# Second attention of a four-layer kernel: rebuilt with scores that have the keys on the partitions

### What does this kernel compute?

```python
def proj(x, W, bias):
    y = x @ W.T + bias
    y = y.reshape(b, s, H, dk, M)            # H=16, dk=8, M=4
    return jnp.transpose(y, (0, 2, 1, 3, 4))
...
def interfere(x):
    return x + 0.1 * amp[0] * jnp.einsum('bhsdi,hij->bhsdj', x, interference)
qh, kh, vh = (interfere(qh), interfere(kh), interfere(vh))
scores = jnp.einsum('bhqdm,bhkdm->bhqkm', qh, kh) / math.sqrt(dk)
weights = jax.nn.softmax(scores, axis=3)
out = jnp.einsum('bhqkm,bhkdm->bhqdm', weights, vh)
out = jnp.transpose(out, (0, 2, 1, 3, 4)).reshape(b, s, dm)
return out @ Wo.T + bo
```

### What was edited?

The second attention gets a function of its own, written out over 32 steps (chunk, token block) of two beats each; a beat holds two heads (eight channels). Scores are computed twice. The first time they have the queries on the partitions, one pass of the high parts, with stationary and moving data on 32 partitions (one head); VectorE takes the row maximum of two banks (128 x 1024) in one instruction. The maxima of a step are turned by TensorE, spread into m_rows by VectorE, and enter the second scores, which have the keys on the partitions, as one more product with a row of ones after the three passes. ScalarE then takes one exponential of two banks, and its result is already the stationary side of the product with the values: ScalarE makes its high part, GpSimd its low part, and the transposes of probabilities and VectorE's low part are gone. The masked copies for one step are made by eight DMAs, which write each channel's partitions into buffers that were set to zero once. The values of all four chunks are made before the first step instead of in each chunk. The first weights are made between the blocks of the norm.

```diff
+def mixed_head_attention(nc, c, d):
...
+    MIX, DV = 4, 8
...
+    AHEAD, PV_LAG, SUM_LAG, TURN_LAG, OUT_LAG = 3, 2, 4, 5, 6
...
+    KEYS, QUERIES = 4, 3
...
+        kn, qn = sb("kn", [P, 2, TOK], F32R), sb("qn", [P, 2, TOK], F32R)
...
+        pT = pair("pT", [P, 3, 2, HALF], F16)
+        m_rows = sb("m_rows", [P, 2, HALF], F32R)
+        qm = sb("qm", [P, QUERIES, 2, MIX, P], F32R)
+        km = sb("km", [P, KEYS, MIX, P], F32R)
...
+        v_aug, v_rest = sb("v_aug", [P, B, G * PAIRS, VW], BF16), sb("v_rest", [P, 2, D])
...
+        minus_max = sb("minus_max", [P, 2, P])
+        ones_row = sb("ones_row", [P, P], F32R)
...
+        S, ST, OB, TB, OUT, PJ = c.bank[0:2], c.bank[2:4], c.bank[4], c.bank[5], c.bank[6], c.bank[7]
...
+        EARLY = c.bank[4:8]
...
+        early = ["fb", "wv0", "wv1", "wv2", "wv3", "wk", "wq", "k0", "k1", "v0", "q0", "v1", "q1"] + [f"v{b}" for b in range(2, B)]
...
+        AFTER_NORM = early[7:]
...
+            def lay_keys(T):
+                g, b = divmod(T, B)
...
+                if T >= KEYS:
+                    sp.wait_ge(s_full, 4 * (T - KEYS + 1))
+                for m in range(MIX):
+                    sp.dma_start(fp(km[m::MIX, T % KEYS, m, :]), fp(kn[m::MIX, 0, tokens(b)])).then_inc(keys_landed[T % KEYS], 16)
+            def lay_queries(T):
+                g, b = divmod(T, B)
...
+                if T >= QUERIES:
+                    sp.wait_ge(st_full, 4 * (T - QUERIES + 1))
+                for m in range(MIX):
+                    sp.dma_start(fp(qm[m::MIX, T % QUERIES, :, m, :]), fp(qn[m::MIX, :, tokens(b)])).then_inc(queries_landed[T % QUERIES], 16)
...
+            for T in range(STEPS):
+                lay_queries(T)
+                if T + 2 < STEPS:
+                    lay_keys(T + 2)
...
+            for b in range(B):
+                rest = v_rest[:, b % 2, :].rearrange("p (h e) -> p h e", e=DV)
+                one = c.ones[:, 0:1].unsqueeze(2).broadcast_to([P, G * PAIRS, DV])
+                pool.wait_ge(early_free, early_tile(f"v{b}") + 1)
+                nc.gpsimd.tensor_tensor(v_aug[:, b, :, DV:2 * DV], rest, one, ALU.mult).then_inc(v2_ready, 1)
+                pool.wait_ge(v2_ready, b + 1)
+                nc.gpsimd.tensor_tensor(v_aug[:, b, :, 2 * DV:3 * DV], rest, v_aug[:, b, :, DV:2 * DV], ALU.subtract).then_inc(v3_ready, 1)
+                nc.gpsimd.tensor_tensor(c.x[:, b, :], c.x[:, b, :], out_bias[:, :], ALU.add).then_inc(bias_added, 1)
+            for h in range(BEATS):
+                pool.wait_ge(p_high, h + 1)
+                nc.gpsimd.tensor_tensor(pT[1][:, h % 3, :, :], prob[:, h % 2, :, :], pT[0][:, h % 3, :, :], ALU.subtract).then_inc(p_low, 1)
+                if h % 16 == 12 and h // 16 + 1 < G:
+                    split_wo(h // 16 + 1)
...
+                elif name[0] == "v":
+                    b = int(name[1])
+                    if b == 0:
+                        pe.wait_ge(early_free, early_tile("wv3") + 1)
+                    for k in range(KC):
+                        ins = split_passes(nc, bank[:, :], [x[:, k, tokens(b)] for x in c.ctxT], [x[:, k, :] for x in wv], k == 0, k == KC - 1)
+                    ins.then_inc(early_full, 1)
...
+            def scores(h):
+                T, j = divmod(h, 2)
+                b = T % B
+                if j == 0:
+                    pe.wait_ge(keys_landed[T % KEYS], 64 * (T // KEYS + 1))
+                if h:
+                    pe.wait_ge(max_ready, h)
+                else:
+                    pe.wait_ge(norm.low, B)
+                for u in range(2):
+                    rows = slice(32 * (2 * j + u), 32 * (2 * j + u + 1))
+                    nc.tensor.matmul(S[u][:, :].rearrange("p (m t) -> p m t", m=MIX), qn[rows, 0, tokens(b)], km[rows, T % KEYS, :, :],
+                                     start=True, stop=True).then_inc(s_full, 1)
+            def turned_scores(h):
+                T, j = divmod(h, 2)
+                b = T % B
+                if h:
+                    pe.wait_ge(p_ready, h)
+                if j == 0:
+                    pe.wait_ge(queries_landed[T % QUERIES], 64 * (T // QUERIES + 1))
+                for n, (x, y) in enumerate(PASSES):
+                    for u in range(2):
+                        rows = slice(32 * (2 * j + u), 32 * (2 * j + u + 1))
+                        nc.tensor.matmul(ST[u][:, :].rearrange("p (m t) -> p m t", m=MIX), kn[rows, x, tokens(b)],
+                                         qm[rows, T % QUERIES, y, :, :], start=n == 0, stop=False)
+                if j == 0:
+                    pe.wait_ge(m_ready, T + 1)
...
+                for u in range(2):
+                    rows = slice(32 * (2 * j + u), 32 * (2 * j + u + 1))
+                    nc.tensor.matmul(ST[u][:, :], ones_row[rows, :], m_rows[rows, T % 2, :], start=False, stop=True).then_inc(st_full, 1)
+            def values(h):
+                T, j = divmod(h, 2)
+                g, b = divmod(T, B)
+                pe.wait_ge(p_low, h + 1)
+                if j == 0 and T:
+                    pe.wait_ge(o_step, 2 * T)
...
+                for u in range(2):
+                    for m in range(MIX):
+                        head = (2 * j + u) * MIX + m
+                        out = OB[:, head * VW:(head + 1) * VW]
+                        for part in range(2):
+                            ins = nc.tensor.matmul(out, pT[part][:, h % 3, u, m * P:(m + 1) * P], v_aug[:, b, g * PAIRS + head, :],
+                                                   start=part == 0, stop=part == 1)
+                ins.then_inc(pv_done, 1)
...
+            for beat in range(-AHEAD, BEATS + OUT_LAG + 1):
+                if 0 <= beat < BEATS:
+                    turned_scores(beat)
+                if 0 <= beat - PV_LAG < BEATS:
+                    values(beat - PV_LAG)
+                if 0 <= beat + AHEAD < BEATS:
+                    scores(beat + AHEAD)
+                if beat % 2:
+                    T = (beat + 1) // 2
+                    if 0 <= T < STEPS:
+                        pe.wait_ge(max_ready, 2 * T + 2)
...
+                        before = (beat - 1 - OUT_LAG) // 2 + 1
+                        if before > 0:
+                            pe.wait_ge(x_added, before)
+                        if T:
+                            pe.wait_ge(m_ready, T)
+                        nc.tensor.transpose(OUT[:, 0:P], minus_max[:, T % 2, :], c.ident).then_inc(turned_max, 1)
+                    T = (beat - TURN_LAG) // 2
+                    if 0 <= T < STEPS:
+                        pe.wait_ge(o_ready, T + 1)
+                        if T:
+                            pe.wait_ge(oT_low, T)
+                        nc.tensor.transpose(TB[:, 0:P], o_sb[:, T % 2, :], c.ident).then_inc(o_turned, 1)
+                else:
+                    T = (beat - OUT_LAG) // 2
+                    if 0 <= T < STEPS:
+                        g = T // B
+                        pe.wait_ge(oT_low, T + 1)
+                        pe.wait_ge(m_ready, min(beat // 2 + 1, STEPS))
+                        if T:
+                            pe.wait_ge(x_added, T)
+                        if T % B == 0:
+                            pe.wait_ge(wo_split, g + 1)
+                        split_passes(nc, OUT[:, :], [x[:, T % 2, :] for x in oT], [x[:, g % 2, :] for x in wo], True, True).then_inc(out_full, 1)
+                g, r = chunk_of(beat), beat % 16
+                if beat >= 0 and g < G and r in PASS_AT:
+                    name = PASS_AT[r]
+                    ks = range(KC)
+                    if name[0] != "w":
+                        n = [x for x in sorted(PASS_AT) if PASS_AT[x] == name].index(r)
+                        ks = ((0,), (1, 2), (3,))[n]
...
+            for beat in range(-AHEAD, BEATS + OUT_LAG + 1):
+                if 0 <= beat < BEATS:
+                    act.wait_ge(st_full, 2 * beat + 2)
+                    if beat >= 2:
+                        act.wait_ge(p_low, beat - 1)
+                    nc.scalar.activation(prob[:, beat % 2, :, :], ST_PAIR, ACT.Exp).then_inc(p_ready, 1)
...
+                if 0 <= beat < BEATS:
+                    act.wait_ge(p_ready, beat + 1)
+                    if beat >= 3:
+                        act.wait_ge(pv_done, beat - 2)
+                    nc.scalar.copy(pT[0][:, beat % 3, :, :], prob[:, beat % 2, :, :]).then_inc(p_high, 1)
...
+                    if b >= 2:
+                        dve.wait_ge(v3_ready, b - 1)
+                    nc.vector.tensor_tensor(v_rest[:, b % 2, :].rearrange("p (h e) -> p h e", e=DV),
+                                            bank[:, :].rearrange("p (h e) -> p h e", e=DV), v_aug[:, b, :, 0:DV],
+                                            ALU.subtract).then_inc(early_free, 1)
...
+            for beat in range(-AHEAD, BEATS + OUT_LAG + 1):
+                T = (beat - SUM_LAG) // 2
+                if beat % 2 == 0 and 0 <= T < STEPS:
+                    r = T % 2
```

(71 more changed lines are left out.)

284 lines of the change are left out of this document (added).

### What did one profiled run look like?

One profiled execution on the slowest core, in us unless ns is written; L12 is line 12 of the kernel. 1 busy time (PEld: TensorE's weight loads), 2 busy tenths in 40 slices (PEclk: granted clock), 3 DMA queues, 4 the chain that ended last, 5 costly groups with the idle time before them and its releaser, 6 DMA issues. The chain is left out here.

```text
span 1713.9 us, 28207 instructions
## 1 busy us (share of the span) xinstructions
PE 1496.6 (87%) x9626; PEld 1245.1 (73%) x9626; DVE 1067.4 (62%) x2141; ACT 859.8 (50%) x2808; POOL 692.0 (40%) x697
## 2 busy tenths in 40 slices
PE   5888787889898986877999888999999999999966
PEld 5766666778787865666777677878788787878755
DVE  6788875686868686466666646364645455554654
ACT  5666622676767673025454245464545545363531
POOL 2211040734444424044444257373736465554520
PEclk9999988999999996967999989999999999999997
DMA  3000011000000001013323011010001010101001
GB/s 133 13 14 7 1 44 48 9 19 8 20 7 2 2 1 44 17 43 108 110 73 110 0 64 38 25 37 24 37 24 61 0 61 0 61 12 49 1 13 50
DMA packets 18002, 59.60 MB, mean 35 GB/s; under 512 B 3072, under 2 KB 3328, under 8 KB 15616
## 3 DMA queue, kind: packets, MB, share of 16 engines
q1 hardware_dynamic: 17920, 58.52, 10.3%
HBM read 56.41 MB, written 2.10 MB: 34 GB/s over the span
## 5 line engine op out<-in xcount | busy, mean ns | idle before, releaser
L727 ACT ACTIVATE a_prob<-bank,a_minus_max 128x128 f32<-128x128 f32 x768 | 220.9, 380 | 65.1 <-DVE a_minus_max L839 63.9
L839 DVE TENSOR_REDUCE a_minus_max<-bank 128x4 f32<-128x512 f32 x192 | 130.6, 680 | 69.1 <-PE bank L49 69.0
L1797 ACT ACTIVATE a_prob<-a_prob,a_minus_max 128x128 f32<-128x128 f32 x256 | 99.8, 391 | 123.7 <-DVE a_minus_max L1868 123.1
L49 PE MATMUL bank<-a_wo_hi,a_oT_hi 128*128 128x512 f32 x320 | 136.5, 426 | 25.9 <-DVE a_oT_lo L1874 18.1
L855 DVE TENSOR_TENSOR a_pT_lo<-bank,a_pT_hi 128x512 f16<-128x512 f32 x192 | 131.3, 684 | 25.5 <-ACT a_pT_hi L723 24.9
L723 ACT CAST a_pT_hi<-bank 128x512 f16<-128x512 f32 x192 | 114.3, 595 | 39.9 <-PE bank L620 39.4
L49 PE MATMUL bank<-a_wo_hi,a_oT_lo 128*128 128x512 f32 x320 | 127.6, 399 | 0.0
L49 PE MATMUL bank<-a_wo_lo,a_oT_hi 128*128 128x512 f32 x320 | 127.3, 398 | 0.0
L620 PE MATMUL bank<-consts_sb,a_prob 128*128 128x128 f32 x768 | 115.7, 273 | 0.0
L620 PEld LDWEIGHTS bank<-consts_sb,a_prob 128*128 128x128 f32 x768 | 96.3, 141 | 25.9 <-issue 0.4
L1874 DVE TENSOR_TENSOR a_oT_lo<-bank,a_oT_hi 128x512 fp32r<-128x512 f32 x64 | 44.2, 691 | 102.6 <-ACT a_oT_hi L1803 102.6
(11 more groups left out here) (296 smaller groups left out, 4810.4 us busy)
## 6 DMA issues: line engine op xcount, KB each, us to landing
f_packed<-in_L_packed SPq DMA_DIRECT2D x11, 768.0 KB, 4.8
a_raw<-in_L_wq SPq DMA_DIRECT2D x8, 1024.0 KB, 4.8
a_raw<-in_L_wo SPq DMA_DIRECT2D x8, 1024.0 KB, 4.7
f_scales<-in_L_s SPq DMA_DIRECT2D x22, 256.0 KB, 5.4
a_raw<-in_L_wkv SPq DMA_DIRECT2D x8, 512.0 KB, 3.2
a_w_nat<-in_L_wqkv SPq DMA_DIRECT2D x4, 768.0 KB, 4.9
f_scales<-in_L_s SPq DMA_DIRECT2D x44, 64.0 KB, 4.6
x<-in_x SPq DMA_DIRECT2D x2, 1024.0 KB, 6.6
```

What stands on the lines that cost most here:

```text
L49: ins = nc.tensor.matmul(out, stationary[s], moving[m], start=first and n == 0, stop=last and n == 2)
L727: ins = nc.scalar.activation(prob[:, n % 4, h * P:(h + 1) * P], S[n % 2][:, h * P:(h + 1) * P], ACT.Exp, bias=minus_max[:, n % 4, h:h + 1])
L839: nc.vector.tensor_reduce(minus_max[:, n % 4, :], scores, AX.X, ALU.max, negate=True).then_inc(max_ready, 1)
L1797: ins = nc.scalar.activation(prob[:, n % 3, h, :], prob[:, n % 3, h, :], ACT.Exp, bias=minus_max[:, n % 3, h:h + 1], accum_out=sums[:, n % ...
```

### How fast was the old version?

| what | value |
|---|---|
| median of 3 runs | 1716.35 us |
| profiled execution | 1715.65 us, span 1713.9 us |
| busy over the span | PE 1496.6 us (87%), PEld 1245.1 (73%), DVE 1067.4 (62%), ACT 859.8 (50%), POOL 692.0 (40%) |
| 440 to 550 us, inside the changed stage | PE busy 100.49 us of 110, DVE 82.64, ACT 76.96, POOL 41.40; granted TensorE clock 1.00 |
| 270 to 312 us, around the start of that stage | PE busy 31.56 us of 42; granted clock 0.84 |

### Faster or slower?

Change in run time: +1.9%.

The changed kernel takes 1747.47 us (median of 4 runs, 1738.63 to 1755.17), the kernel before 1713.3 us beside it: the ratio is 1.0194, 95% interval 1.0135 to 1.0254. It is slower by 34 us, where 1630 us were forecast. The profiled execution, the longest of the four, took 1755.17 us; its span is 1753.3 us.

The account below looks back on a forecast made before the run. Four engines near 5 to 6 us with in-order handovers were to give 7 us a step; 55 start + 224 loop + 10 tail = 289 us, 93 less, shaded to 86: 1630 us, range 1590 to 1690.

Parts of the forecast that it names:

- the price of 0.22 us for a 512-column product: Loop, TensorE: a 512-column product costs 0.22 us by spacing; twenty on 32 rows a step take 4.4 us serially, 2.2 paired.
- TensorE's 5.8 us of each step: Loop, TensorE: 2.2 us of paired products plus an estimated 3.6 us of other work; 8.0 us if products run serially.
- The other three: Loop, per step: VectorE near 5.5 us, ScalarE 5 us with its share of projections, GpSimd 2 x 2.5 us.
- The step of 7 us: Loop: four engines near 5 to 6 us each, with in-order handovers, were expected to give 7 us per step.
- the loop of 224 us: Changed stage's loop: steps of 7 us each, 224 us in all.
- The pairing: Loop, TensorE: two heads of a pair, on different partitions, run side by side; twenty products take 2.2 us instead of 4.4.
- The start: Before the first step: GpSimd's value parts and additions take 8 x 3.75 = 30 us; first step about 55 us in, not 30.
- The way to the slower side: Loop: paired products run serially and each step's round stalls to 11 us; stage 417 us, kernel 1752 us; slower 0.08.

### Why was the prediction wrong?

The forecast was 1630 us; the kernel took 1747.47 us, against 1713.3 us before.

**Main cause: TensorE's clock fell from 0.99 to 0.61 of 2.4 GHz in the new loop.** The changed kernel has all its score products, 20 of 512 columns in each step of two beats, on 32 of the 128 rows. In the loop of 64 beats the granted clock averages 0.61, in its last 14 beats it is 0.50 (1.2 GHz), where the loop before had 0.99. TensorE is busy 307 us of 331 in the loop, the other engines wait for it, and at the low clock a 512-column product takes 0.43 us instead of 0.23. With the scores put on all 128 rows (each head then gets the sum of four heads' scores), the clock was 0.98, the loop took 287.4 us instead of 331.3 although the products of two heads no longer ran side by side, and the kernel took 1707.12 us, 0.9947 of the kernel before (0.9923 to 0.997). That undoes the 34 us by which the change is slower, but it is a test and not a repair, since it computes something else.

**It is the rows, not gaps, streaming or drains.** Four more products a beat raised the clock of the loop to 0.78 when they had 128 rows (1782.75 us) and left it at 0.57 when the same columns had 32 rows (1839.19 us). With the scores on 128 rows and four changes a beat to a small product on 32 rows and back, the clock stayed at 0.95. And in the last 14 beats of the changed kernel TensorE is busy for 60.68 of 61.90 us at clock 0.50, with all scores on 128 rows for 48.42 of 54.10 us at clock 1.00, so waiting can't be the reason. Inside the changed kernel's loop, too, the clock rose to 1.00 in or right behind nine products on 128 rows in a row, at five of six such places, and stayed at 0.50 through the last 14 beats, where at most three came together. How the chip weighs rows is not shown; shown is that the same columns bring the clock up on 128 rows and not on 32. The page "TensorE: Matmul & The Clock Gate" of the Trainium skill, in the section "Part 1: The HAM clock gate", says that the gate goes by how busy TensorE has been; by the busy time of this profile that does not describe the loop, and the measurement decides.

**The step of the forecast that failed** is the price of 0.22 us for a 512-column product, and with it TensorE's 5.8 us of each step (two beats). The price was read from a stretch at the full clock and carried into a loop that had another kind of product; that the clock was a result of the work, and could move with it, was not asked. TensorE is busy for 307.26 / 32 = 9.6 us of a step instead of 5.8. The other three were sized about right: VectorE 5.9, ScalarE 4.6 and GpSimd 4.4 us, where the forecast had 5.5, 5 and 5. The step of 7 us came out at 331.3 / 32 = 10.4 us, and the loop of 224 us at 331 us: 107 us more, where the whole kernel came out 117 us above the forecast.

**The pairing was right.** The forecast had the two heads of a pair, on different partitions, run side by side, and they do: at the low clock the six products of the second scores start within 563.58 - 562.13 = 1.45 us, 0.24 each instead of 0.43. The Trainium skill's page "TensorEngine Tiling (Array Packing)" says under "Key Properties" that tiles operate independently, and the trace agrees for these two. The same list of the Trainium skill says that a change of the tiling mode drains TensorE; the trace fits that (0.56 us from the pair of products with the ones to the first product with the values, against 0.43 us between products of one kind), though a drain has no line of its own there. The forecast had no term for that; four changes and two small products measured 0.74 us a beat at the high clock. VectorE and ScalarE got lighter as forecast (252 to 190 us and 233 to 146 us in the loop), and it bought nothing, because neither was the limit: with GpSimd, which kept its 142 us, they idle 140 to 189 us of the loop.

An estimate of what the full clock would have given: the loop with all scores on 128 rows has five slots of 0.22 us a beat more than the paired one; 287.4 - 64 x 5 x 0.22 = 217 us, close to the 224 us of the forecast. No run had pairs and the full clock together for a whole loop; single beats of the changed kernel that had both took 3.0 to 3.8 us, which would be 190 to 243 us for 64.

**The start was under-sized.** It was put at 55 us, about 25 us and then GpSimd's 3.75 us for each of eight token blocks. It took 66.9 us (30.3 before). GpSimd's part was sized well (3.5 us a block where it didn't wait), but it ran beside TensorE's, which was the limit: 25 us of norm and weights at clock 0.66, then 34 us of twelve tiles of keys, queries and values, 2.8 us each (busy for 32.84 of the 34 us from 318 to 352 us at clock 1.00), then 8 us of the first maxima, their turn and the second scores. The values of three of the four chunks were made between the items of the loop before, so that part was moved, not added; with a loop that is hardly shorter, the start is a loss of 37 us. Stage for stage: 37 us more at the start, 6 us less in the loop, 2 us less at the end, 29 us in this execution. The profiled executions are 39 us apart; the other 11 us lie in the unchanged stage ahead, at a lower clock, and their cause is open.

**The way to the slower side was named with the wrong reason.** It spoke of pairs that run one after another and of a round of waits of 11 us a step, which gave 1752 us. The pairs did run side by side, TensorE waited for only 24 of the 331 us, and the 10.4 us came from the clock: that 1752 us lies close to the measured 1747.47 us is chance.

**What the loop still leaves.** With the first scores issued right behind the second scores the kernel took 1676.41 us, 0.9757 of before (0.9715 to 0.9799): four heads then run side by side, one time slot and two changes a beat go, and TensorE's low clock costs less because there is less for it to do (7.24 instead of 9.07 us for two beats at 1.2 GHz).

### What carries over to other kernels?

A product's price belongs to a clock: before a TensorE cost is carried into a new loop, ask whether the new products use all rows, and read the granted clock of the new stage before anything else. Packing 32-row products side by side saves time slots and can lose the clock, so full rows may be faster than half as many slots on 32 rows (here they held four heads' sums; rows filled with zeros were not tried). Here products on 32 rows did best next to each other, with all four row groups at work and fewer changes back to 128 rows.

### What did the runs show of the hardware?

- TensorE at 98% busy (60.68 of 61.90 us) stayed at 1.2 GHz where 20 of its 23 products of 512 columns a step had 32 rows; the same 14 beats with all scores on 128 rows had 2.4 GHz with TensorE 90% busy (48.42 of 54.10 us).
- With four 512-column products a beat added on 128 rows the loop had a mean clock of 0.78, with the same columns on 32 rows 0.57 (0.61 without them).
- Products of four heads on four 32-row groups and four banks overlap: first scores started in the middle of the second scores, and two beats, with two changes each fewer, fell from 9.07 to 7.24 us at the same clock.
- Four changes between 32-row and 128-row products and two products of 32 columns cost 0.74 us a beat at a clock of 0.95 to 0.98.
